# Table steps that read node values from a ScalarE copy, with a ring of four scratch banks

**Profile.** The page is one execution under the profiler, slowest core; times in us unless marked ns, Lnnn a source line. Parts: engine busy times, 40 slices in busy tenths (PEclk is TensorE's granted clock), DMA queues, the critical chain, the costliest instruction groups (busy, mean ns, idle before and its releaser), DMA issues.

```text
span 637.7 us, 13668 instructions
## 1 busy us (share of the span) xinstructions
PE 567.9 (89%) x4419; PEld 410.0 (64%) x4419; DVE 587.9 (92%) x937; ACT 520.5 (82%) x1130; POOL 450.0 (71%) x657
## 2 busy tenths in 40 slices
PE   3889899999998999999999999999999999999874
PEld 1566666666665676666666666666666666666653
DVE  3999999999998679999999999999999999999974
ACT  3778988889887669888988899888988898888831
POOL 4765899999995746668866776678766776678702
PEclk9999999999996669999999999999999999999965
DMA  7720200300000000000000000001000000000000
GB/s 221 270 90 22 85 7 2 117 22 26 26 26 6 26 22 10 22 27 26 26 23 26 26 27 6 25 27 26 26 23 27 26 25 6 26 5 6 5 0 13
DMA packets 20120, 23.13 MB, mean 36 GB/s; under 512 B 3412, under 2 KB 11732, under 8 KB 20052
## 3 DMA queue, kind: packets, MB, share of 16 engines
q1 hardware_dynamic: 20052, 22.26, 11.3%
HBM read 20.15 MB, written 2.10 MB: 35 GB/s over the span
## 4 chain that ended last, share of the span: by engine, by line
PE 45%; ACT 35%; DVE 10%; issue 9%; SPq 1%; DMA 0%; POOL 0%; POOLq 0%; DVEq 0%
ACT hot L553 21%; PE ps_main L458 12%; ACT tableT L559 11%; PE ps_ring L419 8%; PE ps_ring L475 5%; PE ps_ring L439 5%; DVE acc L693 4%; PE ps_ring L380 4%; DVE acc L688 3%; PE ps_ring L479 3%; PE ps_ring L476 3%; PE ps_q L395 2%; PE ps_ring L428 1%; ACT pq L546 1%; ACT uv L567 1%
## 5 line engine op out<-in xcount | busy, mean ns | idle before, releaser
L553 ACT ACTIVATE hot<-ps_ring,hot_bias 128x512 fp32r<-128x512 f32 x416 | 265.4, 686 | 31.5 <-PE ps_ring L419 28.6
L693 DVE TENSOR_TENSOR acc<-ps_main,acc 128x512 f32<-128x512 f32 x448 | 273.2, 678 | 5.5 <-PE ps_main L458 5.0
L458 PE MATMUL ps_main<-hot,tableT 64*128 64x256 f32 x1664 | 229.6, 342 | 15.8 <-DVE acc L688 5.6
L688 DVE TENSOR_TENSOR acc<-ps_main,acc 128x1024 f32<-128x1024 f32 x160 | 195.4, 1221 | 21.9 <-PE ps_main L458 20.5
L458 PEld LDWEIGHTS ps_main<-hot,tableT 64*128 64x128 f32 x1664 | 142.5, 194 | 65.8 <-issue 23.6
L853 POOL TENSOR_TENSOR parts<-table,parts 128x832 fp32r<-128x832 f32 x64 | 125.6, 1962 | 5.2
L851 POOL CAST parts<-table 128x832 fp32r<-128x832 f32 x64 | 56.1, 877 | 103.4 <-DVE best L705 101.1
L428 PE MATMUL ps_ring<-ident_r,parts 128*128 128x128 f32 x832 | 115.6, 262 | 10.2 <-ACT tableT L559 9.6
L559 ACT ACTIVATE tableT<-ps_ring 128x512 fp32r<-128x512 f32 (+1 forms) x224 | 121.2, 573 | 1.5 <-PE ps_ring L428 1.5
L428 PEld LDWEIGHTS ps_ring<-ident_r,parts 128*128 128x128 f32 x832 | 87.7, 145 | 46.0 <-issue 36.2
L419 PE MATMUL ps_ring<-mask,sign 64*128 64x256 bf16 (+1 forms) x832 | 100.1, 286 | 11.4 <-ACT hot L553 7.4
(11 more groups left out here) (86 smaller groups left out, 659.8 us busy)
## 6 DMA issues: line engine op xcount, KB each, us to landing
adj_in<-in_adj_dram SPq DMA_DIRECT2D x32, 256.0 KB, 2.7
adj_all<-in_adj_dram SPq DMA_DIRECT2D x8, 1024.0 KB, 6.3
x_in<-in_x_dram SPq DMA_DIRECT2D x32, 64.0 KB, 2.5
out_dram<-result SPq DMA_DIRECT2D x32, 64.0 KB, 1.5
sign_f<-in_sign_dram SPq DMA_DIRECT2D x1, 832.0 KB, 4.5
w_ms<-in_L_gnn_W_post_dram SPq DMA_DIRECT2D x2, 48.0 KB
w_mx<-in_L_gnn_W_post_dram SPq DMA_DIRECT2D x2, 48.0 KB
w_fold<-in_L_gnn_W_post_dram SPq DMA_DIRECT2D x2, 48.0 KB
```

Of the source, the lines that this page charges most:

```text
L458: last = pe.matmul(ps_main[(c + f) % 2][:, j, r % 2, :], tableT[c % 2][rows, r, :], hot[c % 2][rows, hot_place(r), :], start=True, stop=True)
L553: nc.scalar.activation(hot[c % 2][:, 2 * f:2 * f + 2, :], bank("hot", FILLS * b + f)[:].rearrange("p (a n) -> p a n", a=2), ACT.Relu, bias ...
L688: nc.vector.tensor_tensor(a, ps_main[(c + r) % 2][:], a, ALU.max).then_inc(s_acc, 1)
L693: nc.vector.tensor_tensor(a, ps_main[(c + r) % 2][:, j], a, ALU.max).then_inc(s_acc, 1)
```

**Starting point.**

| What | Value |
|---|---|
| median of three runs | 638.72 us |
| the profiled execution's own time | 639.47 us |
| span of its profile | 637.7 us |
| TensorE busy, mean granted clock | 567.9 us (89%), 0.952 |
| VectorE busy | 587.9 us (92%) |
| ScalarE busy | 520.5 us (82%) |
| GpSimd busy | 450.0 us (71%) |
| table step, 128x416 / 128x208 / 128x104 / 128x52 | 576 / 360 / 254 / 240 ns |
| round of 128x1024 / half a round, 128x512 | 1221 / 678 ns |
| GpSimd table parts: cast / subtraction, 128x832 | 877 / 1962 ns |
| GpSimd mask / one operation of the statistics | 1493 / 399 to 531 ns |
| start of the accumulator on ScalarE, 128x1024 | 1026 ns |

**Computes.**

```python
# x (32, 256, 64), adj (32, 256, 256) of 0 and 1
h_mod = einsum('bnme,ed->bnmd', concat([h_i, h_j], -1), W_pre) + b_pre
mean, var = masked mean and variance of h_mod over the neighbours m
mx = max(where(adj > 0, h_mod, -1e9), axis=2)
mn = min(where(adj > 0, h_mod, 1e9), axis=2)
m = concat([mean, mx, mn, std], -1)
m_all = concat([m, m * log_deg / 4.86, m * 4.86 / log_deg], -1)
y = x + concat([x, m_all], -1) @ W_post + b_post
out = layernorm(y)
```

**Modification.** The node values get a place in the ring, which grows from three banks to four, so that PSUM is used as before. The matmul takes its bank in the ring's order, ScalarE copies the 128x260 values to one of two new tiles in SBUF after its last copy of the step, and the table steps read that tile. Their other input and their output, the table, lie in SBUF before and after.

```diff
--- before.py
+++ after.py
@@ -66,7 +66,7 @@
 MS_SLOT, SUM_SLOT, ADJ_SLOT, Z_SLOTS, PQ_SLOT, X_SLOT, Q_SLOT = 2, 1, 2, (3, 4), 6, 10, 12
 WHOLE = 5
 PAIRED = 5
-RING = 3
+RING = 4
 STORE_LAG = 6
 DEG_SMALL = 4
 DVE_CHUNKS = 4
@@ -84,7 +84,7 @@
 
 def scratch_uses():
 
-    order = [("adjT", 0), ("xT", 0)]
+    order = [("adjT", 0), ("xT", 0), ("q", 0)]
     for s in range(B + 4):
         at = batches(s)
         for f in range(FILLS):
@@ -105,6 +105,8 @@
                 order.append(("tabT", TFILLS * at["Q"] + T_SLOTS.index(f)))
             if s + 1 < B and f == X_SLOT:
                 order.append(("xT", s + 1))
+            if s + 1 < B and f == Q_SLOT:
+                order.append(("q", s + 1))
     uses = {}
     for k, (kind, i) in enumerate(order):
         uses.setdefault(kind, []).append(k)
@@ -173,6 +175,7 @@
         mask = [sb(f"mask{i}", [P, H, N], BF16) for i in range(2)]
         xT = [sb(f"xT{i}", [D + 1, H, PAD]) for i in range(4)]
         pq = [sb(f"pq{i}", [P, H, 3, D]) for i in range(2)]
+        q_in = [sb(f"q_in{i}", [P, H * PAD]) for i in range(2)]
         table = [sb(f"table{i}", [P, G, S]) for i in range(2)]
         parts = [sb(f"parts{i}", [P, G, 2, S], F32R) for i in range(2)]
         tableT = [sb(f"tableT{i}", [P, R, P], F32R) for i in range(2)]
@@ -203,7 +206,6 @@
         ps_main = [ctx.enter_context(nc.psum_tensor(f"ps_main{i}", [P, 2, 2, N], F32)) for i in range(2)]
         ps_fold = (ps_main[0][0:D, 0, 0, 0:D + 1], ps_main[1][0:D + 1, 0, 0, 0:J * D])
         ps_ring = [ctx.enter_context(nc.psum_tensor(f"ps_ring{i}", [P, 4 * P], F32)) for i in range(RING)]
-        ps_q = ctx.enter_context(nc.psum_tensor("ps_q", [P, 4 * P], F32))
 
 
         s_const = sem("early_constants_loaded")
@@ -391,8 +393,8 @@
 
             def q_rows(b, c):
                 wait(pe, s_copied, copied("xT", b + 1))
-                wait(pe, s_tab, TAB * b)
-                pe.matmul(ps_q[:, 0:H * PAD], w_qq[:], xT[c % 4][0:D].rearrange("d t m -> d (t m)"),
+                take_bank("q", b)
+                pe.matmul(bank("q", b)[:, 0:H * PAD], w_qq[:], xT[c % 4][0:D].rearrange("d t m -> d (t m)"),
                           start=True, stop=True).then_inc(s_q_ps, 1)
 
             def pq_nodes(b, c):
@@ -537,6 +539,11 @@
                 wait(act, s_z_ps, b - 3)
                 nc.scalar.activation(xT[c % 4][0:D, :, 0:P], bank("xT", b)[0:D, 0:H * P].rearrange("p (t m) -> p t m", t=H),
                                      ACT.Copy).then_inc(s_copied, 1)
+
+            def q_copy(b, c):
+                wait(act, s_q_ps, b + 1)
+                wait(act, s_tab, TAB * (b - 1))
+                nc.scalar.activation(q_in[c % 2][:], bank("q", b)[:, 0:H * PAD], ACT.Copy).then_inc(s_copied, 1)
 
             def pq_copy(b, c):
                 wait(act, s_pq_ps, b + 1)
@@ -655,11 +662,14 @@
                         tableT_copy(q, c - 1, T_SLOTS.index(f))
                     if s + 1 < B and f == X_SLOT:
                         xT_copy(s + 1, c + 1)
+                    if s + 1 < B and f == Q_SLOT:
+                        q_copy(s + 1, c + 1)
 
             act.wait_ge(s_fill, FILLED - 1)
             set_up()
             adjT_copy(0, 0)
             xT_copy(0, 0)
+            q_copy(0, 0)
             steps(act, one_step)
 
         @block.vector
@@ -667,13 +677,13 @@
             def table_step(b, c, i):
 
                 if i == 0:
-                    wait(dve, s_q_ps, b + 1)
+                    wait(dve, s_copied, copied("q", b + 1))
                     wait(dve, s_lower, H * (b - 1))
                 if i < K:
                     wait(dve, s_tab, TAB * b + i)
                 g = slice(0, G) if i < K - 1 else slice(GH * (i - K + 1), GH * (i - K + 2))
                 i = min(i, K - 1)
-                node = ps_q[:, 0:H * PAD].rearrange("p (g i) -> p g i", i=K)[:, g, i:i + 1].to_broadcast([P, g.stop - g.start, 1 << i])
+                node = q_in[c % 2][:].rearrange("p (g i) -> p g i", i=K)[:, g, i:i + 1].to_broadcast([P, g.stop - g.start, 1 << i])
                 nc.vector.tensor_tensor(table[c % 2][:, g, 1 << i:2 << i], table[c % 2][:, g, 0:1 << i], node, ALU.max) \
                     .then_inc(s_tab, 1)
```

**Outcome.** The kernel now needs 17.5% more time.

| | before | after |
|---|---|---|
| median | 638.78 us (634.27 to 642.39, 4 runs) | 750.05 us (747.68 to 752.43, 4 runs) |
| ratio to before | | 1.1746, 95% interval 1.1662 to 1.183 |
| span of the profile | 637.7 us | 748.7 us |
| VectorE busy / not busy | 587.9 / 49.8 us | 681.6 / 67.1 us |
| mean granted clock of TensorE | 0.952 | 0.812 |

The change made the kernel slower by 17.5%. The span grew by 111.0 us: VectorE's busy time by 93.7, its idle time by 17.3.

What follows compares the result with a forecast made beforehand. VectorE was taken to set the pace, busy 97.4 of 100 us. Waits of 4.4 us per batch (or nearer 3) less 0.5 of slack, say 3.5, over 32 batches: 638.7 + 112 = 751 us, range 705 to 785.

Steps and rivals of the forecast that it cites:

- The mechanism, a wait for the GpSimd operation in flight: VectorE's table steps, once both inputs lie in SBUF, wait for GpSimd's running operation, as the fold seemed to (1.01 us, not 0.69).
- The rival that short steps with a repeated operand don't wait: Table steps don't wait for GpSimd as the fold does; about 636 us; chance of a time within 2%: 0.06.
- The size of the waits: Table steps beside GpSimd's subtractions wait 1.9 and 1.7 us, others together 0.8: 4.4 us per batch, or nearer 3.
- The slack: VectorE idles 0.5 us per batch; taken off the waits, this leaves 2.5 to 3.9 us, say 3.5.
- The copy and the fourth bank "cancel": Copy's 0.4 us on ScalarE against fewer TensorE and ScalarE waits: cancelling, within 0.3 us per batch either way.
- The total: Whole kernel: 3.5 us per batch over 32 batches, 112 us, added to 638.7 us gives 751 us.

**Why the prediction was right, and where it was not.**

**Main cause.** Moving the table steps' second operand from PSUM to SBUF made them wait for GpSimd. With a copy added but the steps still reading PSUM, the kernel took 634.55 us; with the steps reading that copy, 749.33 us; the full change took 750.05 us. The table steps' time went from 82.5 to 178.7 us, 96.2 of the 111.0 us by which the span grew.

**The mechanism, a wait for the GpSimd operation in flight: right.** The forecast read it from folds that took 1.01 instead of 0.69 us beside a tree of additions. After the change a 104-element step that began 0.67 us into a 1.96 us subtraction ended 0.12 us after it, and one that began 0.02 us into another did too. With the subtraction cut into four pieces the 104- and 208-element steps fell from 1438 and 1720 to 497 and 706 ns, though GpSimd's work had grown; with the subtraction left out, to 280 and 383 ns, and the kernel took 616.59 us. The rival that short steps with a repeated operand don't wait (about 636 us) is dead. The Trainium skill says this too: SBUF — State Buffer, section "Who interferes with whom", has a VectorE instruction with two SBUF inputs contend with a GpSimd instruction that reads SBUF, the later one blocking fully until the first ends. The durations above agree with it (0.12 us from the end of one to the end of the other).

**The size of the waits: too large.** Forecast per batch: 1.9 us for the 104-element step, 1.7 for the 208-element step and together 0.8 for the three of 416, 4.4 in all. Measured over all 32 batches: 1.19 us (1438 - 253 ns), 1.36 us (1720 - 361) and 0.44 us (three times 723 - 577), 3.0 in all; in the 18 steady batches from 300.87 us on alone 3.3 (106.7 us of table steps against 46.5 before). Two things were left out of it. First, part of a step's own time passes during the wait: the steps ended 0.12 and some 0.23 us after the subtraction, though alone they last 0.25 and 0.36. Second, the starts of before were taken as fixed. In eight of the 18 steady batches the 104-element step did begin 0.02 to 0.08 us into the subtraction and lasted 2.01 to 2.06 us. In the other ten VectorE had first waited 0.3 to 0.6 us for ScalarE's start of the accumulator, so the step began 0.44 to 0.68 us in and lasted 1.41 to 1.65. The 416-element steps lost 0.14 us each beside the statistics, mostly two of the three per batch, and nothing where they met none.

**The slack: right in part.** Forecast: 0.5 us of VectorE's idle time per batch absorbs part of the wait. With the steps reading SBUF and a ring of three, four steady batches ran at full clock: VectorE was busy 20.67 to 20.95 of 20.98 us, where it had been busy 17.46 of 17.98. So 0.2 to 0.5 us was absorbed, and the batch was 3.0 us longer. In the changed kernel no steady batch ran at full clock, and VectorE's idle time rose from 0.5 to 1.5 us per batch.

**TensorE's clock: missing from the forecast.** The mean granted clock fell from 0.952 to 0.812, and steady batches averaged 22.37 us, 1.4 more than the 20.98 us of those batches at full clock with three banks (the average of that kernel's own steady batches was 21.94, 1.0 more). At the lower clock the half-size rounds come from TensorE too late: VectorE's idle time before them rose from 5.5 to 32.7 us, while that before the full-size rounds fell from 21.9 to 11.0. A delay of VectorE is enough to bring this about. With 2.5 us per batch of plain VectorE work, one input from PSUM, added to the kernel before instead, the clock fell to 0.853 and batches took 22.14 us in place of 20.02 where it was low. That kernel took 726.13 us. Whether all of the change's fall comes from the delay is not shown.

**The copy and the fourth bank "cancel": wrong in kind, harmless here.** The forecast let the copy's 0.4 us on ScalarE (395 ns measured) stand against shorter waits by the fourth bank. With the copy alone a steady batch stayed at 17.98 us and the ratio was 1.0059 (1.0013 to 1.0105). The fourth bank does save time where VectorE isn't held up: without the subtraction 616.59 us with four banks against 637.57 with three. With the waits in place it gave nothing that can be measured (ratios 1.1746 with four and 1.1809 with three, intervals that overlap). A likely reason, not tested by itself, is that TensorE then waits for VectorE anyhow: its idle time before look-ups that ended with a full-size round of VectorE's was 5.6 us before and 54.6 after.

**The total.** 751 us forecast, 750.05 measured. The closeness is partly luck, as three errors offset one another. The sum took 3.5 us per batch for all 32 batches, 112 us. In the 18 steady batches the growth was 4.39 us (402.73 us against 323.77): 3.3 of longer table steps and most of the rest idle time of VectorE at a lower clock, which the forecast didn't have. So the waits were taken too large and the clock was left out. And the growth was not the same in all batches: the 11 measured ahead of the steady ones grew by 29.3 us, 2.7 each, as three of them had been slow at a low clock before (68.26 us) and took no longer after (67.35 us). At 4.39 us in each of the 32 the loss would have been 140 us and not 111.

**What to carry to other kernels.**



**What the runs showed that I had not expected.**

**The clock falls to its lower level within a batch whose delays make TensorE wait.** Windows of 2 us of the changed kernel:

```profile
461.00:463.00 2.00, 1.68 (x10) 1.25 (x10) 2.00 (x3) 0.94 (x6) 2.00 (x2) 1.00 0.07 18
463.00:465.00 2.00, 0.90 (x8) 0.47 (x8) 2.00 (x3) 0.30 (x1) 1.76 (x4) 0.84 0.00 0
465.00:467.00 2.00, 1.95 (x12) 1.48 (x11) 2.00 (x3) 1.75 (x3) 1.69 (x4) 0.50 0.00 0
```

```profile
464.10 0.58 PE L460 MATMUL ps_main<-hot,tableT 64*128 64x256 f32 x4 [1.32 <-DVE acc L698]
```

TensorE had waited 1.32 us for a round that VectorE took late, and was busy 0.90 of 2 us; the granted clock is 0.84 in that window and 0.50 in the next, which is 1.2 of 2.4 GHz.

**The wait works both ways.** GpSimd's `pool_b<-ms,uv` went from 457 to 669 ns and its `var` operation from 531 to 881, with unchanged work; GpSimd is busy 481.3 of 748.7 us, so I take this to cost little here; no run tests it.

**Four banks remove nearly all of VectorE's idle time once the subtraction is gone** (0.03 us per batch instead of 0.5), and bring a kernel that leaves the subtraction out to 616.59 us, against 637.57 us with three banks and 638.78 us before the change.

**Three batches took up their waits whole.** Three in a row around the end of the degree sums ran at clocks of 0.61 to 0.89 before the change. Their table steps too grew, from 7.7 to 17.6 us, but together the three took 67.35 us in place of 68.26.
